# The second token group's causal convolution: two taps on ScalarE, two on VectorE, the sum on GpSimd

**Trace summary.** How to read it: one execution, slowest core, us unless ns; L and a number is a source line. 1 busy time by engine, 2 the same in 40 slices (tenths; PEclk the granted TensorE clock), 3 DMA queues, 4 the chain that set the end, 5 groups by cost and what they waited for, 6 DMA issues and landing times.

```text
span 412.6 us, 8645 instructions
## 1 busy us (share of the span) xinstructions
PE 357.3 (87%) x2864; PEld 241.6 (59%) x2868; DVE 350.4 (85%) x727; ACT 276.8 (67%) x592; POOL 280.6 (68%) x329
## 2 busy tenths in 40 slices
PE   4899999979998999886988899998889778889774
PEld 1566767666766765453555567666666556647442
DVE  1569888777989778958899999989999999988795
ACT  2276599749966993489658679857874554166574
POOL 0055566555647472248987699999999699986830
PEclk9999999999999999998899999999999999999999
DMA  6981011010100000019400000276000000000001
GB/s 203 389 329 53 2 51 41 14 51 3 53 2 0 2 3 0 2 40 259 114 2 0 2 1 29 82 185 143 2 1 2 0 2 0 2 0 2 13 27 64
DMA packets 22623, 22.41 MB, mean 54 GB/s; under 512 B 1042, under 2 KB 20242, under 8 KB 22068
## 3 DMA queue, kind: packets, MB, share of 16 engines
q1 hardware_dynamic: 22020, 21.39, 16.5%
q10 hardware_dynamic: 560, 0.48, 0.4%
HBM read 20.75 MB, written 1.12 MB: 53 GB/s over the span
## 4 chain that ended last, share of the span: by engine, by line
PE 28%; DVE 24%; issue 17%; POOL 16%; ACT 13%; DMA 1%; DVEq 0%; POOLq 0%; PEldq 0%; ACTq 0%
POOL both L1867 12%; DVE both L1573 7%; PE ps L531 7%; PE ps L500 4%; ACT both L1162 3%; PE ps L483 3%; DVE xc L1539 2%; DVE both L1405 2%; PE ps L518 2%; PE ps L561 2%; ACT both L1002 2%; PE ps L548 2%; DVE f_s L1665 1%; ACT both L1148 1%; PE ps L735 1%
## 5 line engine op out<-in xcount | busy, mean ns | idle before, releaser
L1867 POOL TENSOR_TENSOR both<-both 128x1024 f32<-128x1024 f32 x64 | 149.4, 2360 | 8.7 <-DVE both L1573 8.3
L1573 DVE TENSOR_TENSOR_SCAN both<-both,ps 128x1024 f32<-128x1024 f32 x64 | 142.9, 2272 | 6.1 <-PE ps L735 6.0
L1813 POOL TENSOR_SCALAR both<-both,rden 128x256 f32<-128x256 f32 x128 | 61.7, 496 | 61.4 <-DVE rden L1412 61.4
L1162 ACT ACTIVATE both<-delta,a_neg 128x504 f32<-128x504 f32 x120 | 74.9, 704 | 11.2 <-DVE both L1573 11.1
L745 PE MATMUL ps<-con,both 128*128 128x128 f32 x512 | 71.6, 278 | 7.6 <-POOL both L1867 7.5
L1002 ACT ACTIVATE both<-both,negmax 128x256 f32<-128x256 f32 x128 | 63.3, 498 | 16.9 <-DVE negmax L1405 16.9
L745 PEld LDWEIGHTS ps<-con,both 128*128 128x128 f32 x512 | 56.1, 141 | 29.4 <-issue 16.0
L735 PE MATMUL ps<-both 32*128 32x256 f32 x512 | 46.6, 433 | 9.8 <-DVE both L1573 7.3
L1405 DVE CUSTOM_DVE_ANT_0 both<-ps,both 128x256 f32<-128x256 f32 x128 | 46.9, 417 | 6.7 <-PE ps L483 5.5
L531 PE MATMUL ps<-both 128*128 128x512 f32 x64 | 32.8, 637 | 7.4 <-DMA both<-in_ctx_t 6.0
L500 PE MATMUL ps<-con,both 128*128 128x128 f32 x256 | 38.2, 275 | 0.0
(11 more groups left out here) (145 smaller groups left out, 603.8 us busy)
## 6 DMA issues: line engine op xcount, KB each, us to landing
both<-bounce SPq DMA_DIRECT2D x16, 512.0 KB, 5.5
both<-in_ctx_t SPq DMA_DIRECT2D x8, 512.0 KB, 3.7
both<-in_wg SPq DMA_DIRECT2D x1, 1024.0 KB, 8.8
both<-in_wu SPq DMA_DIRECT2D x1, 1024.0 KB, 10.8
both<-in_wd SPq DMA_DIRECT2D x1, 1024.0 KB, 12.6
win_sb<-in_win SPq DMA_DIRECT2D x1, 1024.0 KB, 14.6
resid<-in_x SPq DMA_DIRECT2D x1, 896.0 KB, 6.4
both<-in_wkv SPq DMA_DIRECT2D x1, 512.0 KB, 3.7
```

Of the source, the lines that this page charges most:

```text
L1162: act.activation(da[sl % 2].rearrange("p (a s n t) -> p a s n t", a=GT, n=HN, s=2)[:, :, :, n, 1:L], delta[:, idx % RING_D].rearrange("p ( ...
L1573: dve.tensor_tensor_scan(h_sb[:, hu % RING_H], da[e.slot % 2][:, e.tt * HU:(e.tt + 1) * HU], bank(inflow_bank(hu), 2), 0.0, ALU.mult, ALU. ...
L1813: pool.tensor_scalar(s, s, rden[:, u, q:q + 1], 1.0, ALU.mult, ALU.mult).then_inc(normed, 1)
L1867: pool.tensor_tensor(g_sb[:, hu % RING_G].rearrange("p (n s t) -> p s n t", n=HN, s=2), h_sb[:, hu % RING_H].rearrange("p (s n t) -> p s n ...
```

**Starting point.**

| what | before |
|---|---|
| median of three runs | 415.11 us |
| the profiled execution's own time | 414.41 us |
| its span in the trace | 412.6 us |
| granted clock of TensorE, mean share of full speed | 0.991 |
| busy share of the span: PE, VectorE, ScalarE, GpSimd | 87%, 85%, 67%, 68% |
| chain that ended last, by engine: PE, VectorE, GpSimd, ScalarE | 28%, 24%, 16%, 13% |
| largest lines of that chain | GpSimd L1867 (weighing) 12%, VectorE L1573 (scan) 7% |
| VectorE L1539 (convolution taps), both groups | 24 instructions, median 730 ns |
| ScalarE L1094 (first tap) | 4 instructions, median 779 ns |

**Task.**

```python
# DI = 512 channels, DC = 4 taps, sequences of L = 64, 16 sequences
xi, z = (xz[..., :DI], xz[..., DI:])
xc = lax.conv_general_dilated(jnp.swapaxes(xi, 1, 2), conv_w, (1,), [(DC - 1, 0)],
                              feature_group_count=DI, ...)   # causal
xc = jnp.swapaxes(xc + conv_b[None, :, None], 1, 2)
xc = jax.nn.silu(xc)
y = _ssm(xc, x_proj_w, dt_w, dt_b, A_log, D_skip)            # scan over time
```

**Patch.** For group 1 alone, ScalarE makes two scaled taps out of the PSUM bank: the newest with the bias into `xc`, as before, and the next one into a second tile, a part of `zst` that is not in use then. VectorE adds one older tap to each of the two. GpSimd adds the second tile to the first, one element later in time, after weighing 5, 9, 11 and 13. SiLU waits for GpSimd's addition, and the PSUM bank is free after VectorE's second instruction. Group 0's convolution computes what it did.

```diff
         def convolved(g, c):
-            return NC * DC + (c + 1) * (DC - 1) if g else (c + 1) * DC
+            return NC * DC + (c + 1) * 2 if g else (c + 1) * DC
+
+        def late_taps(c):
+            return zst[:, 1, c].rearrange("p (s t) -> p s t", s=SG)
...
             def silu_xc(g, c):
-                act.wait_ge(conv_step, count(convolved(g, c)))
+                if g:
+                    act.wait_ge(taps_added, count(c + 1))
+                else:
+                    act.wait_ge(conv_step, count(convolved(g, c)))
...
             def tap_first(c):
...
                                bias=vec[:, VEC_CONVB + c:VEC_CONVB + c + 1]).then_inc(first_tap, 1)
+                act.activation(zst[:, 1, c], bank(SPARE_BANK), ACT.Copy,
+                               scale=vec[:, VEC_CONVW + w - 1:VEC_CONVW + w]).then_inc(second_tap, 1)
...
             def convolve(g, c):
...
                     dve.wait_ge(first_tap, count(c + 1))
+                    dve.wait_ge(second_tap, count(c + 1))
...
+                if g:
+                    dve.scalar_tensor_tensor(acc[:, :, 2:], inner[:, :, 0:L - 2], weight(2), acc[:, :, 2:],
+                                             ALU.mult, ALU.add).then_inc(conv_step, 1)
+                    late = late_taps(c)
+                    dve.scalar_tensor_tensor(late[:, :, 2:L - 1], inner[:, :, 0:L - 3], weight(3), late[:, :, 2:L - 1],
+                                             ALU.mult, ALU.add).then_inc(conv_step, 1)
+                    return
...
+            def add_taps(c):
+                pool.wait_ge(conv_step, count(convolved(1, c)))
+                acc = xc[:, ring_x(1, c)].rearrange("p (s t) -> p s t", s=SG)[:, :, 1:]
+                pool.tensor_tensor(acc, acc, late_taps(c)[:, :, 0:L - 1], ALU.add).then_inc(taps_added, 1)
...
                 weigh(hu)
                 if hu == 2:
                     pool_resid(t7)
+                if hu in (5, 9, 11, 13):
+                    add_taps((5, 9, 11, 13).index(hu))
```

More of the change, by code:

```diff
@@ L302, in build @@
         conv_step, xc_ready = sem("conv_step", DVE), sem("xc_ready", ACTE)
-        first_tap = sem("first_tap", ACTE)
+        first_tap, second_tap = sem("first_tap", ACTE), sem("second_tap", ACTE)
+        taps_added = sem("taps_added", POOL)
         z_silu, z_late = sem("z_silu", ACTE), sem("z_late", DVE)
@@ L1527, in convolve, with weight @@
                     dve.wait_ge(first_tap, count(c + 1))
+                    dve.wait_ge(second_tap, count(c + 1))
                 else:
                     dve.wait_ge(inproj_ready, count(c + 1))
[L1530 to L1540, removed]
+                def weight(back):
+                    at = VEC_CONVW + c * DC + DC - 1 - back
+                    return vec[:, at:at + 1]
+                if g:
[5 more added lines that the diff above has]
+                    return
+                dve.tensor_scalar(acc, inner, weight(0), vec[:, VEC_CONVB + c:VEC_CONVB + c + 1], ALU.mult,
+                                  ALU.add).then_inc(conv_step, 1)
+                for back in range(1, DC):
+                    dve.wait_ge(conv_step, count(c * DC + back))
+                    dve.scalar_tensor_tensor(acc[:, :, back:], inner[:, :, 0:L - back], weight(back), acc[:, :, back:],
+                                             ALU.mult, ALU.add).then_inc(conv_step, 1)
             t0 = Tile(0, 0)
```

**Predicted.** VectorE was taken to bound 204 to 236 us, GpSimd's weighing the rest. 2.9 us saved, some 0.5 given back, put the last convolution 2.1 us sooner and weighing 2.0 us sooner: 413.1 us, range 411.8 to 414.9.

**After the run.** Run time went down by 0.63%.

The changed kernel takes 412.57 us, the median of six runs (411.19 to 413.45), against 415.11 us before, the median of six runs too (414.05 to 415.46). The ratio is 0.9937, with a 95% interval of 0.9924 to 0.9949: 2.5 us or 0.6% faster, clear of noise.

The account below looks back on a forecast made before the run.

Parts of the forecast that it names:

- VectorE sets the pace in the stretch of the convolutions: From 204 to 236 us VectorE is almost gapless and sets the pace; GpSimd idles 7.7 us there, all waiting for scans.
- VectorE saves 0.75 us in each convolution: VectorE loses one tap of three in each of four convolutions; three take 2.25 us, so about 2.9 us together.
- four additions of about 1.2 us fit into GpSimd's idle time: GpSimd's four 504-element additions, 4.8 us together, barely fit its 7.7 us idle; the last ends before the next scan does.
- ScalarE's later second tap gives back about 0.5 us: Third convolution: VectorE arrives at about 223.0, ScalarE's second tap ends at about 223.5, so some 0.5 us is lost.
- the 2.1 us by which it let the last convolution end sooner: Walking the chain of the four convolutions, the last one ends about 2.1 us sooner.
- GpSimd's gapless weighing sets the pace: From 235 us on; time is won only as the weighing at 235.32 starts earlier, at about 233.3, 2.0 us won.
- The strongest way to a slower kernel: Additions of 2 us or more, or late second taps everywhere, hold weighing to 236 or later: 416.0 us; slower had 0.11.

**Why the prediction was right, and where its reasoning failed.**

The prediction was 413.1 us, 2.0 us faster, and 412.57 us was measured, 2.5 us faster. The main cause of the measured outcome is that VectorE, whose chain sets the pace from the convolutions to the feed-forward network, is held by each of the four convolutions for 1.26 us instead of 2.16 us: from the first convolution to the scan behind the last it is 23.77 us instead of 26.72 us, and VectorE's first statistics of the feed-forward input, which GpSimd waits for some 93 us behind that scan, come 2.97 us sooner in two pairs of traces (119.60 and 119.59 us from the start of the first convolution, against 116.63 and 116.62 us). With a third tap put back on VectorE alone, and GpSimd's and ScalarE's new work kept, 1.95 us of that was lost. The waits of the scans for TensorE on this way were 4.6 us in the changed kernel, with the additions left out and with the third tap back alike. The cause is shown in this stage; in the medians that third tap cost 0.57 us only (413.14 against 412.57 us).

Point by point:

- That VectorE sets the pace in the stretch of the convolutions: right. GpSimd had 7.7 us of idle time there, and 6.3 us in a second trace of the kernel before; all of it was waiting for scans.
- That VectorE saves 0.75 us in each convolution, 2.9 us together: the mechanism was right, the size too small. It saves 0.90 us, 3.6 us together. The term left out that the two taps that remain work on different tiles: one starts 0.63 us behind the other instead of 0.75 us. With the second tap made to wait for the first, the stage took 0.39 us longer.
- That four additions of about 1.2 us fit into GpSimd's idle time, the last one before the next scan ends: right in the length, 1,256 ns each, but they did not fit. Of the 6.3 us of idle time of the second trace, the scans that came 2.95 us sooner leave 3.35 us for 5.0 us of additions, 1.65 us too little, and the weighing behind the last addition started about 1.7 us after its scan had ended. It cost nothing all the same, for the reason given two points below: with the additions left out those first statistics came at the same 116.63 us. The Trainium skill, "Perfetto Trace Analysis", section "Optimizing Scalar/DVE Operations", warns that VectorE and GpSimd share a read port, so that moving work between them might not help; here it did, and scans (2,272 ns mean before, 2,271 ns after) and weighings (2,360 and 2,367 ns) kept their lengths.
- That ScalarE's later second tap gives back about 0.5 us at the third convolution: right, VectorE waited 0.56 us there. Counted from the first convolution, VectorE's arrival and the end of ScalarE's tap both came 0.4 to 0.5 us sooner than forecast, so the size is partly luck. The forecast's own terms, 2.9 us less 0.5, give 2.4 us, and not the 2.1 us by which it let the last convolution end sooner; nothing shows the other 0.3 us.
- That from 235 us on GpSimd's gapless weighing sets the pace, so that time is won only as far as the weighing that started at 235.32 us starts earlier: this step failed. The row of weighings without a gap that it was read from starts at 279.95 us, and in the kernel before GpSimd still waited 0.42 us for a scan at 247.50 us. Measured from the first convolution that weighing came 1.4 us sooner (27.64 instead of 29.08 us) and the first statistics 2.97 us sooner; without the additions it came another 1.5 us sooner and the statistics not at all. After the change GpSimd was gapless because it was behind, within the four units that the rings of buffers between scan and weighing allow, and it caught up at 320 us, where it waited 3.82 us for VectorE before the change and 3.08 us after. Both waits before the change, the 0.42 us and the 3.82 us, stood in the trace that the prediction was made from.

So that the number was near is partly luck. By its own rule the kernel should have won 1.4 us in this stage, as much as that weighing; it won 2.97 us, as much as VectorE. The 2.0 us lie between the two because the forecast set a limit that isn't there, and then let the weighing follow VectorE's last convolution, whose gain it had put too low (2.1 us where 2.95 us were measured). The strongest way to a slower kernel, GpSimd held up by additions of 2 us or more, didn't come about, but it wasn't far off: with the additions doubled (4.9 us more work on GpSimd) the kernel took 415.52 us, and all of the gain was gone. By that one trace the changed kernel has 0.4 to 0.7 us of margin on GpSimd.

Of the 2.97 us won in the stage, the medians show 2.5 us. The rest is not settled: the time from the first statistics to the end was 86.8 and 87.4 us in two traces of the kernel before and 87.6 and 88.7 us in two of the changed kernel, longer where TensorE's granted clock was lower, and the medians carry that.

**What to carry to other kernels.**

An engine without a gap is not yet the engine that sets the pace: behind a ring of buffers it can be busy all the time because it is late. To see which it is, follow it to the next place where it waits, and see for whom, or take work from it and see whether that event moves. When work is taken from an engine on the critical chain, count also the waits between its own instructions that go with it. And before giving work to an idle engine, don't take its next long wait for slack: here a wait of 3.08 us was worth 0.7 us at most, since a late engine stops others before it gets there.

**What the runs showed of the hardware that was not expected.**

- A wait of a VectorE instruction on the one right before it costs 0.12 us in taps of 488 to 504 elements: 0.75 us from start to start with the wait, 0.62 to 0.65 us without.
- TensorE's granted clock was below 1 in some executions between 190 and 200 us (0.66, 0.83 or 1.00) and between 388 and 400 us (0.72, 0.86 or 1.00), for the same kernel too. What TensorE did before doesn't tell these apart: from 380 to 390 us it was busy for 6.82 of the 10 us where the clock was 0.72 behind that and for 6.88 where it was 0.86 (both in the changed kernel), and in the kernel before for 8.41 where it was 0.86 and for 8.43 where it was 1.00. The time from the first statistics to the end goes with the clock in the four traces of the two kernels, 88.7, 87.6 and 87.4, and 86.8 us, while the stage that the change touches repeats to 0.01 us. A change of 0.5% is better read from such a stage than from the whole time, though here the whole time moved less than the stage.
